# Attention stage in waves of three: three score buffers, one transpose buffer, one output buffer

**Trace summary.** How to read it: one execution, slowest core, us unless ns; L and a number is a source line. 1 busy time by engine, 2 the same in 40 slices (tenths; PEclk the granted TensorE clock), 3 DMA queues, 4 the chain that set the end, 5 groups by cost and what they waited for, 6 DMA issues and landing times.

```text
span 3364.6 us, 39956 instructions; the slowest of 8 cores (3338.6 to 3364.6 us)
## 1 busy us (share of the span) xinstructions
PE 2357.9 (70%) x12872; PEld 1164.9 (35%) x12872; DVE 2059.2 (61%) x2799; ACT 1577.4 (47%) x1925; POOL 1224.3 (36%) x908
## 2 busy tenths in 40 slices
PE   2987666675315888888877787788888887666670
PEld 1433444432102433333333343333333333333330
DVE  5000666514477777777777767777777777555646
ACT  5012555401325665666654455466656665333421
POOL 0232000000025555555554554555555555333320
PEclk9997666787656899999998898899999998887885
DMA  5653000032223333333333443333233322222225
GB/s 164 70 52 39 14 1 1 1 50 38 88 31 54 49 45 50 51 49 44 47 51 57 76 72 63 61 51 44 45 51 51 48 42 37 57 51 50 57 50 187
DMA packets 95150, 179.62 MB, mean 53 GB/s; under 512 B 9824, under 2 KB 35040, under 8 KB 90336
## 3 DMA queue, kind: packets, MB, share of 16 engines
q0 software_dynamic: 82048, 121.67, 26.2%
q1 hardware_dynamic: 5984, 30.21, 2.6%
q10 hardware_dynamic: 6912, 25.17, 1.9%
HBM read 273.48 MB, written 25.17 MB: 89 GB/s over the span
## 4 chain that ended last, share of the span: by engine, by line
PE 36%; issue 15%; DVE 14%; ACT 13%; DMA 12%; POOL 9%; ACTq 1%; DVEq 0%; POOLq 0%; SPq 0%
PE pps L968 15%; POOL RD L847 6%; ACT RB L871 4%; PE pjp L1061 4%; DMA RB<-wgu 3%; PE wop L515 3%; DVE RD L841 3%; PE qps L330 3%; DMA ppart<-RG 2%; PE kvps L361 2%; PE aps L484 2%; POOL RB L847 2%; DMA RD<-wp 2%; PE trc L862 2%; ACT RB L811 2%
## 5 line engine op out<-in xcount | busy, mean ns | idle before, releaser
L968 PE MATMUL pps<-RC,RB 128*128 128x512 bf16 x4096 | 975.1, 402 | 1.6 <-SPq L85 1.6
L968 PEld LDWEIGHTS pps<-RC,RB 128*128 128x128 bf16 x4096 | 419.5, 103 | 530.8 <-issue 107.9
L847 POOL TENSOR_TENSOR RD<-RD 128x1024 bf16<-128x1024 bf16 x216 | 476.7, 2224 | 245.5 <-DVE RD L841 245.5
L1061 PE MATMUL pjp<-RA,RB 128*128 128x512 bf16 x2048 | 488.5, 403 | 1.1 <-DVE ssq_h L1013 1.1
L847 POOL TENSOR_TENSOR RB<-RB 128x1024 bf16<-128x1024 bf16 x168 | 466.8, 2795 | 20.2 <-DVE RB L841 18.9
L871 ACT ACTIVATE RB<-trc 128x1024 bf16<-128x1024 bf16 x272 | 278.4, 1023 | 208.2 <-PE trc L862 190.0
L778 POOL DMA_DIRECT2D RB<-wgu x128 | 71.7, 560 | 789.4 <-ACT RB L816 547.2
L788 DVE TENSOR_REDUCE qrow<-RD 128x16 f32<-128x1024 bf16 x216 | 257.8, 1215 | 104.2 <-DMA RD<-wp 91.9
L1061 PEld LDWEIGHTS pjp<-RA,RB 128*128 128x128 bf16 x2048 | 210.4, 103 | 266.8 <-issue 55.6
L871 ACT ACTIVATE RB<-trd 128x1024 bf16<-128x1024 bf16 x112 | 114.7, 1024 | 387.3 <-PE trd L862 203.6
L833 DVE TENSOR_TENSOR RB<-RB,qthr 128x1024 bf16<-128x1024 bf16 x168 | 198.4, 1222 | 141.4 <-ACT RB L811 141.3
(11 more groups left out here) (140 smaller groups left out, 2809.9 us busy)
## 6 DMA issues: line engine op xcount, KB each, us to landing
RB<-wgu POOLq DMA_DIRECT2D x128, 256.0 KB, 6.3
RD<-wgu POOLq DMA_DIRECT2D x128, 256.0 KB, 7.3
RD<-wp POOLq DMA_DIRECT2D x88, 256.0 KB, 5.8
RB<-wp POOLq DMA_DIRECT2D x40, 256.0 KB, 5.4
RA<-x SPq DMA_DIRECT2D x8, 1024.0 KB, 12.4
RF<-wq POOLq DMA_DIRECT2D x64, 128.0 KB, 3.7
RB<-wo POOLq DMA_DIRECT2D x8, 1024.0 KB, 12.8
x2buf<-RA ACTq DMA_DIRECT2D x8, 1024.0 KB, 4.0
```

The source lines that it names most:

```text
L847: p.op("gpsimd", lambda eng, a=sc["qa"], m=sc["qms"], g=sc["qsg"]: eng.tensor_tensor(out=a, in0=m, in1=g, op=ALU.mult), reads=[("qms", k_) ...
L968: p.op("tensor", lambda eng, ps=ps, c=c, m=m, hcl=hcl, wv=wv: eng.matmul(ps[:, m * 512:(m + 1) * 512], lhsT=wv[:, c, hcl * 128:(hcl + 1) * ...
L1061: p.op("tensor", lambda eng, ps=ps, ci=ci, m=m, rb=rb: eng.matmul(ps[:, m * 512:(m + 1) * 512], lhsT=wsl[rb][:, ci * 128:(ci + 1) * 128], ...
```

**Starting point.**

- time, median of 2 runs: 3389.5 us (3366.22 and 3412.78)
- the profiled execution: 3366.22 us, span of its slowest core (3) 3364.6 us
- PE, DVE, ACT, POOL busy over the span: 70%, 61%, 47%, 36%
- attention stage, from first score matmul to last output copy: 325.9 to 656.1 us
- in 326 to 653 us: PE, DVE, ACT busy: 205.5, 210.6, 167.3 us of 327
- granted TensorE clock in that stretch: 0.63 to 0.68

**Computes.**

```python
scores = einsum('bhnqd,bhnkd->bhnqk', qb, kb) / 128
scores = where(valid, scores, neg)            # a band of 512 keys for each query
probs  = softmax(scores, axis=-1)
out    = einsum('bhnqk,bhnkd->bhnqd', probs, vb)
```

**Change tried.** Waves hold three pairs instead of two: 42 waves of three and a last one of two, in place of 64. There are three score buffers (sps, six banks), three of each SBUF buffer (pf, pb, pts; pb moves to other SBUF regions), and of the transposes' target ptp and the output accumulator aps only one each, shared by all members of a wave. PSUM still holds 8 banks. The copy out of ptp goes to ScalarE for members 0 and 2 and to VectorE for member 1. The work per pair is the same.

```diff
@@ -403,13 +403,13 @@
         sc_kv.close()
 
         att_fm = RB[:, 0:HQ * TOK]
-        pf = [RFf[:, i * WIN:(i + 1) * WIN] for i in range(2)]
-        pb = [RF[:, 2560 + i * WIN: 2560 + (i + 1) * WIN] for i in range(2)]
-        pts = [REb[:, 6144 + i * WIN: 6144 + (i + 1) * WIN] for i in range(2)]
+        pf = [RFf[:, i * WIN:(i + 1) * WIN] for i in range(3)]
+        pb = [RI[:, 0:WIN], RI[:, WIN:2 * WIN], RG[:, :].bitcast(BF16)[:, 0:WIN]]
+        pts = [REb[:, 6144 + i * WIN: 6144 + (i + 1) * WIN] for i in range(3)]
         sc_a2 = ExitStack()
-        sps = [sc_a2.enter_context(nc.psum_tensor(f"sps{i}", [128, 1024], F32)) for i in range(2)]
-        ptp = [sc_a2.enter_context(nc.psum_tensor(f"ptp{i}", [128, WIN], BF16)) for i in range(2)]
-        aps = [sc_a2.enter_context(nc.psum_tensor(f"aps{i}", [128, 128], F32)) for i in range(2)]
+        sps = [sc_a2.enter_context(nc.psum_tensor(f"sps{i}", [128, 1024], F32)) for i in range(3)]
+        ptp = sc_a2.enter_context(nc.psum_tensor("ptp", [128, WIN], BF16))
+        aps = sc_a2.enter_context(nc.psum_tensor("aps", [128, 128], F32))
 
         mskv = msk[:, :].rearrange("p (t w) -> p t w", w=WIN)
         att_w = [("att", h, t) for h in range(HQ) for t in range(TT)]
@@ -427,7 +427,7 @@
 
         wo_load(0, 0)
         wo_load(0, 1)
-        waves = [pairs[b0:b0 + 2] for b0 in range(0, len(pairs), 2)]
+        waves = [pairs[b0:b0 + 3] for b0 in range(0, len(pairs), 3)]
 
         def b2_scores(wv):
             for r, (h, t) in enumerate(wv):
@@ -464,31 +464,31 @@
                     reads=[("pf", r), ("rsum", r)], writes=[("pb", r)])
             for r, (h, t) in enumerate(wv):
                 for cch in range(5):
-                    p.op("tensor", lambda eng, pbr=pb[r], pp_=ptp[r], cch=cch: eng.transpose(
-                        pp_[:, cch * 128:(cch + 1) * 128], in_=pbr[:, cch * 128:(cch + 1) * 128],
+                    p.op("tensor", lambda eng, pbr=pb[r], cch=cch: eng.transpose(
+                        ptp[:, cch * 128:(cch + 1) * 128], in_=pbr[:, cch * 128:(cch + 1) * 128],
                         identity=idn[:, :]),
-                        reads=[("pb", r), "idn", ("ptpf", r)], writes=[("ptp", r)])
-                if r == 0:
-                    p.op("scalar", lambda eng, ptr=pts[r], pp_=ptp[r]: eng.activation(
-                        out=ptr, in_=pp_[:, :], func=AF.Copy),
-                        reads=[("ptp", r)], writes=[("pts", r), ("ptpf", r)])
+                        reads=[("pb", r), "idn", ("ptpf",)], writes=[("ptp",)])
+                if r % 2 == 0:
+                    p.op("scalar", lambda eng, ptr=pts[r]: eng.activation(
+                        out=ptr, in_=ptp[:, :], func=AF.Copy),
+                        reads=[("ptp",)], writes=[("pts", r), ("ptpf",)])
                 else:
-                    p.op("vector", lambda eng, ptr=pts[r], pp_=ptp[r]: eng.tensor_copy(
-                        out=ptr, in_=pp_[:, :]),
-                        reads=[("ptp", r)], writes=[("pts", r), ("ptpf", r)])
+                    p.op("vector", lambda eng, ptr=pts[r]: eng.tensor_copy(
+                        out=ptr, in_=ptp[:, :]),
+                        reads=[("ptp",)], writes=[("pts", r), ("ptpf",)])
             for r, (h, t) in enumerate(wv):
                 kv = h // 4
                 for cch in range(5):
                     jj = t + cch
                     vsl = v_tm[:, jj * (HKV * 128) + kv * 128: jj * (HKV * 128) + (kv + 1) * 128]
-                    p.op("tensor", lambda eng, ptr=pts[r], ap_=aps[r], vsl=vsl, cch=cch: eng.matmul(
-                        ap_[:, :], lhsT=vsl, rhs=ptr[:, cch * 128:(cch + 1) * 128],
+                    p.op("tensor", lambda eng, ptr=pts[r], vsl=vsl, cch=cch: eng.matmul(
+                        aps[:, :], lhsT=vsl, rhs=ptr[:, cch * 128:(cch + 1) * 128],
                         start=(cch == 0), stop=(cch == 4)),
-                        reads=[("pts", r)] + ([("apsf", r)] if cch == 0 else []),
-                        writes=[("aps", r)])
-                p.op("scalar", lambda eng, h=h, t=t, ap_=aps[r]: eng.activation(
-                    out=att_fm[:, h * TOK + t * 128: h * TOK + (t + 1) * 128], in_=ap_[:, :], func=AF.Copy),
-                    reads=[("aps", r)], writes=[("att", h, t), ("apsf", r)])
+                        reads=[("pts", r)] + ([("apsf",)] if cch == 0 else []),
+                        writes=[("aps",)])
+                p.op("scalar", lambda eng, h=h, t=t: eng.activation(
+                    out=att_fm[:, h * TOK + t * 128: h * TOK + (t + 1) * 128], in_=aps[:, :], func=AF.Copy),
+                    reads=[("aps",)], writes=[("att", h, t), ("apsf",)])
 
         if "att" in tap_d:
             p.op("sync", lambda eng: eng.dma_start(out=tap_d["att"], in_=att_fm), reads=att_w, dma=True)
```

**Estimate beforehand.** No engine but one wave's chain of handovers was taken to bound the attention stage; 42.7 waves at 9.8 us make 418 us against 327 us, 90 to 95 us onto 3366 us: 3462 us forecast, range 3432 to 3505 us.

**After the run.** The kernel now needs 2.7% more time.

| | before | after |
|---|---|---|
| median of all runs | 3393.3 us (12 runs) | 3465.7 us (13 runs) |
| undisturbed runs | 3364.4 to 3376.4 us | 3453.9 to 3465.7 us |
| profiled execution | 3366.2 us, span of core 3: 3364.6 us | 3454.3 us, span of core 6: 3452.7 us |
| ratio after to before, 95% interval | | 1.0271 [1.0253, 1.0289] |

The kernel became slower by 2.7%, about 90 us. (Some runs of either kernel have the cores of one die at a lower clock for the whole run; the ratio leaves them out.)

What follows compares the result with a forecast made beforehand.

Steps and rivals of the forecast that it cites:

- Three rounds of transposes and copy in a wave: Attention stage: each member's transposes wait for the previous member's copy; three rounds with handovers of 0.15 us take 4.7 us.
- Two more rounds of value matmuls and output copy: Attention wave: the second and third outputs each need their own handover from matmuls to copy, 1.2 us each.
- The whole wave at the low clock: Attention stage, wave of three: 5.3 + 0.7 + 4.3 = 10.3 us.
- the stretch from the transposes to the next exponential: Within an attention wave: about 7.4 us, where it was about 3.1 us before the change.
- The mean of 9.8 us a wave: Attention stage: mean of 10.3 and 9.4 us; 42.7 waves take 418 us against 327 us, 90 to 95 us more.
- the high-clock wave: Attention wave of three where the clock is high: rounds about 0.3 us shorter each, 9.4 us.
- The case against: Attention stage: latency paid 43 times, not 64, more overlap, time stays 3366 us; within 2%: 0.10, faster by over 2%: 0.02.

**Why the prediction was right, and where its terms were off.**

The direction, the size and the cause were right: 3462 us was forecast, undisturbed runs took 3454 to 3466 us, and the range of 3432 to 3505 us held it.

**The main cause.** One transpose buffer and one output accumulator shared by a wave make TensorE and the copying engine take turns where they had overlapped. Shown by changing only that: waves of two, as before the change, but with one buffer of each, took 440.5 us of attention stage against 330.6 us, and the ratio to the kernel before was 1.0316 [1.0253, 1.0379]; the full change took 435.8 us. That is not the clock alone: at the low clock on both sides a wave of two took 6.8 us with single buffers and 5.4 us with its own. The other way round, at 512 keys, waves of three took 382.5 us with the single buffers and 244.3 us with three transpose buffers and two accumulators. The waits name it: in the changed kernel TensorE sat idle 1.05 us before the second group of transposes, until ScalarE's copy was done, 0.74 us before the third, until VectorE's, and 0.64 and 0.52 us before the second and third value matmuls, until ScalarE's output copy; such waits are 126.2 us over the stage. The Trainium skill says in Perfetto Trace Analysis, under Matmuls, that independent matmul groups should rotate through different PSUM banks so that one group's evacuation overlaps the next group's matmuls; these runs agree, with 110 us for two-member waves that stop doing so.

**Three rounds of transposes and copy in a wave, forecast at 4.7 us.** Measured 606.64 - 601.88 = 4.76 us. Right, with a handover after ScalarE's copy of 0.25 us where 0.15 us was taken.

**Two more rounds of value matmuls and output copy, forecast at 1.2 us each.** Measured 1.21 us each (output copies at 606.54, 607.75 and 608.96 us).

**The whole wave at the low clock, forecast at 10.3 us.** Measured 10.14 us from exponential to exponential (598.99 to 609.13 us); the stretch from the transposes to the next exponential was 7.25 us where 7.4 us was forecast.

**The mean of 9.8 us a wave, from waves at both clocks: this term was mis-sized.** It took over the mixture of clocks of the kernel before, 0.66 on average. With TensorE waiting more, the clock was 0.50 in every stretch of the stage, no 128x512 score matmul was shorter than 582 ns (375 ns before), and a wave took 10.08 us on average. Nor was the high-clock wave sized well: 9.4 us allowed a gain in three rounds only, and with seven unused matmuls put into each wave's waits, at a clock of 0.93, a wave took 8.73 us. The stage grew by 105 us on the same core, not by 90 to 95 us: the prediction let the clock stay where it was, and did not ask what longer waits would do to it.

**How much of the loss is the clock.** The changed kernel's stage took 435.8 us at a clock of 0.50 and 377.5 us at 0.93 with the extra matmuls in it. Taking the difference as proportional to the inverse of the clock (58.3 us for 2.00 - 1.08 = 0.92), at 0.66 the stage would take about 405 us: 74 of the 105 us would be the turns themselves and 31 us the clock that they let fall. The kernel before gives a second estimate. Its waves alternate: those whose score matmuls took 0.58 us lasted 5.3 to 5.4 us (most 5.36), those with 0.38 us lasted 4.9 us (most 4.88). Here is one of each, from the exponential at 600.17 to that at 605.04 (4.87 us), and from there to that at 610.36 (5.32 us):

```profile
600.17 0.70 ACT L452 ACTIVATE RF<-sps 128x640 f32<-128x640 f32 x1
...
601.21 0.38 PE L438 MATMUL sps<-RD,RC 128*128 128x512 bf16 x1 [1.31 <-ACT RF L452]
...
605.04 0.70 ACT L452 ACTIVATE RF<-sps 128x640 f32<-128x640 f32 x1
...
606.08 0.59 PE L438 MATMUL sps<-RD,RC 128*128 128x512 bf16 x1 [1.31 <-ACT RF L452]
...
610.36 0.70 ACT L452 ACTIVATE RF<-sps 128x640 f32<-128x640 f32 x1
```

Were all its waves of the slower kind, the stage before would take about 15 us more (32 waves by 0.48 us). By this estimate only 15 us of the 105 are the clock and 90 us the turns: a slower clock costs the kernel before less than the changed one, 0.24 us a pair (0.48 us a wave of two) against 0.50 us a pair (10.14 us a wave of three, against 8.6 us in most waves of the kernel with extra matmuls), as longer matmuls find no copy to hide behind when the engines take turns. Either way the turns are the larger part. The Trainium skill, TensorE: Matmul & The Clock Gate, under What's actually happening, has the clock at one of two levels and set by how busy TensorE has been; the traces agree, since the same score matmul takes 0.38 us at one level and 0.58 us at the other, and more matmuls in the waits brought the high level back. What length of wait lets the clock fall was not tested.

**Why the total still fitted.** The metric is the slowest core. The kernel before's profiled execution had one core at 3364.6 us, 16 us above the median of its cores (3348.2 us); the changed kernel's slowest core was 6 us above the median of its own (3446.4 us). The medians differ by 98 us, the slowest cores by 88 us. The stage was undersized by 10 to 15 us and the start was a slow core: two small errors against each other. That the forecast total of 3462 us lay within 10 us of every undisturbed run is thus partly luck; the direction and the rounds are not. What made that one core slower outside the stage was not looked into.

**The case against, a wave of three in 7.6 us and no loss.** The prediction gave this a small chance. The argument was that the fixed delays of a wave are paid 43 times instead of 64. That gain exists, but only with a buffer for each member: at 512 keys a wave of three took 5.65 us with own buffers, 1.88 us a pair against 2.32 us in waves of two (at a higher clock, too, which by single waves is a small part of it), and 8.85 us, 2.95 us a pair, with single ones. In the change as made, waves of three took 3.40 us of stage for a pair against 3.44 us in waves of two with the same single buffers: grouping three brought back 5 us of stage.

**Which of the two single buffers.** Mostly the transpose buffer. With it alone single, in waves of two, the stage took 412.0 us, 81 of the 110 us; the single accumulator on top of it cost the other 29 us. The accumulator alone was not tried.

**What to carry to other kernels.**

When a wave is widened in a stage that no engine saturates, count the handovers that stay in series, not the waves: a buffer with one copy turns every member's matmuls and evacuation into a round of its own (here 1.2 to 1.8 us). Here single buffers cost 110 us of stage, and a third fewer wave starts gave back 5 us. If PSUM can't hold a copy of each buffer for each member, ask first what a bank is worth to the buffers between TensorE and the copies; in this stage it was worth more there than in a third score buffer. And price the waits twice: where TensorE waits more, its later matmuls may run at the low clock.

**What the runs showed of the hardware.**

Seven added matmuls of 128x512 in each wave, whose results nobody reads, shortened a stage from 435.8 to 377.5 us, because the granted clock rose from 0.50 to 0.93. That is more than half of what the change had lost (58 of 105 us), and it brought the clock far above the 0.66 of the kernel before. A wave of 8.3 to 9.2 us had been expected should the clock rise, and it took 8.73 us; how far it would rise had been left open. TensorE's busy time in the stage did not visibly grow with the extra work (234.4 us of 377.5, where it was 250.7 us of 435.8), since each of its instructions got shorter. (33 of the 297 extra matmuls have no record in the trace; at 0.38 us each they would add some 13 us.)

The clock was 0.50 through the whole stage of the changed kernel although TensorE never sat idle there for more than 1.5 us at a time once the waves ran. The kernel before has waits as long, and a mean clock of 0.66: the longest wait alone does not tell the clock.
